# Third layer without a row norm: centred keys, gamma in the keys, variance from a matrix of the keys; token tiles in order 0, 2, 1, 3; key projection by token halves

### What does this kernel compute?

```python
def _L1_xattn_ref(p, k_v, W_k, b_k, ln_gamma, ln_beta):     # p = _layernorm(x)
    kv = k_v @ W_k.T + b_k                                  # 512 x 128
    out = jnp.einsum('bij,bjd->bid', p, kv)
    sim = jnp.einsum('bid,bjd->bij', out, kv) * 512 ** -0.5
    mu = jnp.mean(sim, axis=-1, keepdims=True)
    var = jnp.var(sim, axis=-1, keepdims=True)
    sim = (sim - mu) * jax.lax.rsqrt(var + 1e-6) * ln_gamma + ln_beta
    return jax.nn.softmax(sim, axis=-1)
...
    x = x + jnp.tanh(g_ffn[0]) * _L0_ffn_ref(_layernorm(x, axis=-1), ...)
    x = x + jnp.tanh(g_xattn[1]) * _L1_xattn_ref(_layernorm(x, axis=-1), ctx_512, ...)
    x = x + jnp.tanh(g_ffn[1]) * _L1_ffn_ref(...)           # rms norm, q, k, v of all heads, attention, MLP
```

### Which lines change?

- The row norm ahead of the third layer is gone. A constant shift of x drops out because the keys are centred, and a scale of x drops out of the layer norm over the scores but for its epsilon; that epsilon, scaled by the tile's variance, is kept (`guard`).
- gamma is multiplied into the centred keys once. The variance of the scores comes from a 128x128 matrix of the keys (`spread`): one product, one elementwise multiplication and one product with ones for each tile, in place of the squares. beta is added by VectorE in the same operation as the scale.
- Tiles go in order 0, 2, 1, 3, so that the core's own tiles are first. The adds of the gathered rows, which VectorE did in the layer before, are interleaved with the third layer; its first two tiles are turned and split inside this phase.
- Queries are projected from tiles 0 and 2 before tiles 1 and 3 are turned, and keys by halves of 256 columns, own tiles first.
- The second half of the products for the value weights moves between the tiles; scaled key weights are written once and copied.

```diff
-SIM_BANKS = (4, 5, 6, 0)
+SIM_BANKS = (4, 5, 6, 4)
+KV_TILES = (0, 2, 1, 3)
+QK_BANKS = (5, 6, 7, 4)
...
 # gpsimd of the layer before
-        for t in range(T - 1):
+        for t in KV_TILES:
             for k in range(TOP_K):
                 blocks.bring_back(pool, t, k)
-        layer_norm_scale(pool, g, 0, ln_v, rstd, nmr, g["moe_ln"], step)
-        for k in range(TOP_K):
-            blocks.bring_back(pool, T - 1, k)
-        for t in range(1, T):
-            layer_norm_scale(pool, g, t, ln_v, rstd, nmr, g["moe_ln"], step)
...
 # phase_kv, tensor
+        rows(0)
+        out(0)
+        rows(1)
+        for n in range(T):
+            spread_out(n)
+            weights(n)
+            squares(n)
+            sim(n)
+            if n + 1 < T:
+                out(n + 1)
+            if n + 2 < T:
+                rows(n + 2)
+        turn(pe, 0)
+        turn(pe, 1)
...
 # phase_kv, vector
+        def guard(n):
+            t = KV_TILES[n]
+            step(dve.bn_stats(g["stats"][:, t, :], x[:, t, :]))
+            step(dve.bn_aggr(g["mv"][:, t, :], g["stats"][:, t, :]))
+            return mark(chain, dve.tensor_scalar(var[:, t:t + 1], g["mv"][:, t, 1:2], LN_EPS, KV_EPS / KV_SCALE ** 2, ALU.add,
+                                                 ALU.mult))
+        def multiplied(n):
+            dve.wait_ge(sp_p, n + 1)
+            dve.tensor_tensor(pairs[:, n, :], bank[:, n, P:2 * P], outT[:, n, :], ALU.mult).then_inc(pr_r, 1)
+        def variance(n, guarded):
+            t = KV_TILES[n]
+            dve.wait_ge(chain.sem, guarded)
+            sq_p.wait(dve, n + 1)
+            dve.scalar_tensor_tensor(sv[:, n:n + 1], bank[:, n, 2 * P:2 * P + 1], 0.0, var[:, t:t + 1], ALU.max, ALU.add)\
+               .then_inc(sv_r, 1)
+        def scaled(n):
+            dve.wait_ge(srs_r, n + 1)
+            dve.wait_ge(sim_p, n + 1)
+            dve.scalar_tensor_tensor(z[:, n, :], bank[:, SIM_BANKS[n], :], sr[:, n:n + 1], beta[:], ALU.mult, ALU.add)\
+               .then_inc(z_r, 1)
...
+        add(0, 0)
+        add(0, 1)
+        first = guard(0)
+        add(1, 0)
+        add(1, 1)
+        second = guard(1)
+        add(2, 0)
+        multiplied(0)
+        add(2, 1)
+        variance(0, first)
+        add(3, 0)
         scaled(0)
         maximum(0)
+        third = guard(2)
+        multiplied(1)
+        variance(1, second)
+        add(3, 1)
+        mixed(0)
         scaled(1)
-        add(0)
         maximum(1)
-        stats = statistics(dve, g, 0, x_r, 1)
+        norm(0)
+        multiplied(2)
+        variance(2, third)
+        mixed(1)
         scaled(2)
-        norm(0, stats)
+        norm(1)
+        maximum(2)
+        fourth = guard(3)
+        multiplied(3)
+        variance(3, fourth)
+        part_lo(dve, 0)
+        mixed(2)
         scaled(3)
-        add(1)
-        maximum(2)
-        stats = statistics(dve, g, 1, x_r, 2)
         maximum(3)
-        norm(1, stats)
-        add(2)
-        norm(2, statistics(dve, g, 2, x_r, 3))
-        add(3)
-        norm(3, statistics(dve, g, 3, x_r, 4))
+        part_lo(dve, 1)
+        norm(2)
+        mixed(3)
+        norm(3)
...
 # phase_attention, tensor
-        pe.wait_ge(xt_l, T)
+        pe.wait_ge(xt_l, SLOTS)
         pe.wait_ge(att.wqk_l, QK_PARTS)
...
+        queries(0)
+        queries(1)
+        tile["turn"](pe, 2)
+        queries(2)
+        queries(3)
+        tile["turn"](pe, 3)
         for o in range(GB):
             pe.wait_ge(q_l, o + 1)
-            project(o, att.wk_hi, att.wk_lo, bank[:, 4 + o, :], lambda a: a, k_p)
+            project(o, att.wk_hi, att.wk_lo, bank[:, QK_BANKS[o], 0:NO], lambda a: tokens(a, 0), k_p)
+        pe.wait_ge(xt_l, T)
+        for o in range(GB):
+            pe.wait_ge(k_l, o + 1)
+            project(o, att.wk_hi, att.wk_lo, bank[:, QK_BANKS[o], 0:NO], lambda a: tokens(a, 1), k_p)
```

More of the change, by code:

```diff
@@ L443, in tensor @@
         pe.wait_ge(cst, 1)
[L444 to L447, removed]
         pe.wait_ge(sig_r, 2)
@@ L1242, in tensor @@
             blocks.down(pe, b)
-        att.wo_a(pe, bank[:, 4, 0:P])
+        pe.wait_ge(g["kv_centre"], 2)
+        blocks.x_l.wait(pe, BLOCKS)
+        for j in range(T):
+            last = pe.transpose(bank[:, 3, j * C:(j + 1) * C], kvT[:, j * P:(j + 1) * P], ident[:])
+        kv_turned.mark(last)
+        att.wo_a(pe, bank[:, 4, 0:P])
+        pe.wait_ge(g["kv_ready"], 1)
+        blocks.h_l.wait(pe, BLOCKS)
+        for j in range(T):
+            last = pe.matmul(bank[:, 5, 0:C], kv[:, j, :], kv[:, j, :], start=j == 0, stop=j == T - 1)
+        kv_turned.mark(last)
         blocks.y_r.wait(pe, BLOCKS)
-        att.value_weights(pe, bank[:, 6:8, :])
+        for m in range(2 * DC):
+            att.value_weights(pe, bank[:, 6:8, :], m)
     def vector(dve):
@@ L1315, in vector @@
         att.query_weights_lo(dve, 1)
+        kv_turned.wait(dve, 1)
+        dve.tensor_tensor(kvT[:], kvT[:], g["gamma"][:], ALU.mult).then_inc(g["kv_scaled_keys"], 1)
+        att.wo_a_by_heads(dve, bank[:, 4, 0:P])
         att.query_weights_lo(dve, 2)
-        att.wo_a_by_heads(dve, bank[:, 4, 0:P])
+        att.query_weights_lo(dve, 3)
         units.acc_r.wait(dve, 2 * T)
[L1321 to L1333, removed]
+        g["weighted"] = (w1, w2)
     return dict(sync=sync, tensor=tensor, scalar=scalar, gpsimd=gpsimd, vector=vector)
@@ L1368, in load_small, with chunks, weights_scaled @@
         sp.dma_start(self.ln2[:], i["ln2_w"]).then_inc(self.small_in, 16)
+    def chunks(self, part):
+        return [slice(c * D, (c + 1) * D) for c in range(part % 2 * DC // 2, (part % 2 + 1) * DC // 2)]
+    def weights_scaled(self, act, part, to):
+        for c, own in enumerate(self.chunks(part), part % 2 * DC // 2):
+            last = act.activation(to[:, own], self.raw[:, part // 2, own], ACT.Copy, scale=self.ln1[:, c:c + 1])
+        return last
     def query_weights_hi(self, act, part):
@@ L1375, in query_weights_hi, with key_weights_scaled, key_weights_hi @@
         act.wait_ge(self.small_in, 48)
[L1376 to L1381, removed]
+        self.weights_scaled(act, part, self.w[:, 0, :])
+        self.weights_scaled(act, part, self.raw[:, 0, :]).then_inc(self.wqk_h, 1)
+    def key_weights_scaled(self, act):
+        for part in (2, 3):
+            self.weights_scaled(act, part, self.raw[:, 1, :]).then_inc(self.k_scaled, 1)
+    def key_weights_hi(self, act, part):
+        act.wait_ge(self.k_scaled, part - 1)
+        own = slice(part % 2 * DC * D // 2, (part % 2 + 1) * DC * D // 2)
+        act.activation(self.w[:, 2, own], self.raw[:, 1, own], ACT.Copy).then_inc(self.wqk_h, 1)
     def query_weights_lo(self, dve, part):
@@ L1406, in wo_a_by_heads, with value_weights @@
         last.then_inc(self.woa_r, 1)
-    def value_weights(self, pe, banks):
+    def value_weights(self, pe, banks, n):
         wv = self.raw[:, 3, :].rearrange("p (c o) -> p c o", c=DC)
         pe.wait_ge(self.woa_r, 1)
[L1411 to L1417, removed]
+        d, m = n // DC, n % DC
+        at = d % 2 * HEADS * RK + m * GH * RK
+        last = pe.matmul(banks[:, d // 2, at:at + GH * RK], wv[:, m, d * P:(d + 1) * P], self.woa[:, m], start=True,
+                         stop=True)
+        if n % (2 * DC) == 2 * DC - 1:
+            last.then_inc(self.wu_p, 1)
     def value_weights_hi(self, act, half, banks):
@@ L1439, in phase_kv @@
     x, bank, ident, tg, kvT, kv = g["x"], g["bank"], g["ident"], g["tg"], g["kvT"], g["kv"]
[L1440 to L1446, removed]
+    beta, spread, one, blocks, chain = g["beta"], g["kv_spread"], g["kv_one"], g["blocks"], g["vector_chain"]
+    n_sc, n_bi, var = g["n_sc"], g["n_bi"], g["var"]
+    xT_hi = g["xT_hi"][:].rearrange("p (c n) -> p c n", c=DC)
+    xT_lo = g["xT_lo"][:].rearrange("p (c n) -> p c n", c=DC)
+    xrT = [g["over"](f"kv_xT{h}", [P, T // 2, N], F32, under) for h, under in enumerate(("h_hi", "h_lo"))]
+    z = g["over"]("kv_z", [P, T, N], F32, "unit_hi0")
+    pairs = g["over"]("kv_pairs", [C, T, P], F32, "unit_hi0", T * N)
     outT = g["over"]("kv_outT", [C, T, P], F32, "unit_lo0", GU)
     att.wu = g["over"]("at_wu", [P, DC, HEADS * RK], F32, "unit_lo0")
+    xn = [g["sil"][:, 0, :], g["sil"][:, 1, :], z[:, 0, :], z[:, 1, :]]
     sr = s_("kv_sim_rstd", [P, T])
@@ L1467, in sync, with normalise, turn @@
         unit_load(sp, g, MLP_FIRST)
         unit_load(sp, g, MLP_FIRST + 1)
+    def normalise(act, n):
+        t = KV_TILES[n]
+        act.wait_ge(n_v, n + 1)
+        act.activation(xn[n], x[:, t, :], ACT.Identity, bias=n_bi[:, t:t + 1], scale=n_sc[:, t:t + 1]).then_inc(n_r, 1)
+    def turn(pe, n):
+        pe.wait_ge(n_r, n + 1)
+        pe.wait_ge(sv_r, n + 1)
+        for c in range(DC):
+            last = pe.transpose(bank[:, n, c * P:(c + 1) * P], xn[n][:, c * P:(c + 1) * P], ident[:])
+        last.then_inc(nt_p, 1)
@@ new lines, in turned, with part_hi, part_lo @@
+    def turned(n):
+        t = KV_TILES[n]
```

(185 more changed lines are left out.)

136 lines of the change are left out of this document (74 added, 62 removed).

### Where does the old version spend its time?

How to read it: one execution, slowest core, us unless ns; L and a number is a source line. 1 busy time by engine, 2 the same in 40 slices (tenths; PEclk the granted TensorE clock), 3 DMA queues, 4 the chain that set the end, 5 groups by cost and what they waited for, 6 DMA issues and landing times.

```text
span 416.0 us, 5295 instructions; the slowest of 8 cores (406.1 to 416.0 us)
## 1 busy us (share of the span) xinstructions
PE 306.0 (74%) x1686; PEld 258.7 (62%) x1686; DVE 293.4 (71%) x643; ACT 228.7 (55%) x409; POOL 153.6 (37%) x314
## 2 busy tenths in 40 slices
PE   4500005599998884899676963897869989999996
PEld 1100005368886763677556832886769989999995
DVE  0899998847698995788635768441868865866654
ACT  2789994644637652566457576532065865445520
POOL 4377770525201551143115676851052110522400
PEclk9955556579999999699987595599658998999999
DMA  6899400442599999279863480588900057471001
GB/s 141 276 351 276 144 1 0 142 163 101 193 318 276 292 337 314 93 254 307 297 227 111 116 304 1 177 184 170 188 3 1 3 177 278 153 236 69 2 0 50
DMA packets 18651, 69.93 MB, mean 168 GB/s; under 512 B 3914, under 2 KB 4362, under 8 KB 14730
## 3 DMA queue, kind: packets, MB, share of 16 engines
q1 hardware_dynamic: 15792, 51.02, 39.6%
q0 software_dynamic: 2640, 17.53, 13.3%
q10 hardware_dynamic: 192, 1.05, 1.1%
HBM read 54.35 MB, written 10.49 MB: 156 GB/s over the span
## 4 chain that ended last, share of the span: by engine, by line
PE 51%; DVE 21%; DMA 11%; POOL 5%; ACT 4%; SPq 4%; issue 3%; ACTq 0%; DVEq 0%; POOLq 0%
PE bank L648 17%; DVE gr_junk L569 8%; PE bank L678 8%; PE bank L969 5%; DMA outputs_by_expert<-bl_out 5%; PE bank L1865 5%; PE bank L1016 3%; SPq L1752 3%; PE bank L1970 3%; DMA unit_raw<-in_moe_w,ro_weights_at 3%; DVE unit_lo L278 2%; POOL bl_back L930 2%; PE bank L1955 2%; PE bank L453 1%; PE bank L439 1%
## 5 line engine op out<-in xcount | busy, mean ns | idle before, releaser
L278 DVE TENSOR_TENSOR unit_lo<-unit_raw,unit_hi 128x1024 fp32r<-128x1024 f32 x65 | 86.8, 1374 | 10.0 <-ACT unit_hi L269 4.9
L269 ACT ACTIVATE unit_hi<-unit_raw 128x1024 fp32r<-128x1024 f32 x50 | 50.1, 1055 | 6.2 <-DMA unit_raw<-in_moe_w,ro_weights_at 6.2
L278 POOL TENSOR_TENSOR unit_lo<-unit_raw,unit_hi 128x1024 fp32r<-128x1024 f32 x10 | 24.7, 2473 | 59.5 <-ACT unit_hi L269 59.5
L453 PE MATMUL bank<-ident,gr_sim 128*128 128x128 f32 x32 | 6.2, 382 | 47.4 <-DVE gr_sim L591 47.4
L1035 POOL CAST unit_hi<-unit_raw 128x1024 fp32r<-128x1024 f32 x13 | 15.8, 1217 | 62.2 <-PE bank L1016 40.0
L482 ACT ACTIVATE gr_junk<-gr_sim,gr_mid 128x512 bf16<-128x512 f32 x48 | 34.6, 723 | 3.9 <-POOL gr_mid L524 1.5
L648 PE MATMUL bank<-ml_xT_hi,unit_hi 128*128 128x256 f32 x128 | 36.5, 285 | 0.0
L648 PE MATMUL bank<-ml_xT_hi,unit_lo 128*128 128x256 f32 x128 | 36.3, 284 | 0.0
L648 PE MATMUL bank<-ml_xT_lo,unit_hi 128*128 128x256 f32 x128 | 36.3, 283 | 0.0
L453 PEld LDWEIGHTS bank<-ident,gr_sim 128*128 128x128 f32 x32 | 6.0, 295 | 47.6 <-issue 47.6
L1016 PE MATMUL bank<-unit_hi,bl_hT_hi 128*128 128x512 f32 x30 | 14.2, 472 | 18.8 <-DVE bl_hT_lo L1003 18.8
(11 more groups left out here) (339 smaller groups left out, 979.4 us busy)
## 6 DMA issues: line engine op xcount, KB each, us to landing
unit_raw<-in_moe_w SPq DMA_DIRECT2D x10, 1536.0 KB, 11.9
unit_raw<-in_mlp_w SPq DMA_DIRECT2D x8, 1536.0 KB, 8.2
rows_by_expert<-bl_kept SPq DMA_DIRECT2D x1, 3840.0 KB, 28.8
bl_kept<-rows_by_expert SPq DMA_DIRECT2D x15, 256.0 KB, 6.7
outputs_by_expert<-bl_out SPq DMA_DIRECT2D x15, 256.0 KB, 4.1
at_K<-h_hi SPq DMA_DIRECT2D x8, 256.0 KB, 6.8
unit_hi<-in_values POOLq DMA_DIRECT2D x1, 1056.0 KB, 8.0
unit_lo<-in_values POOLq DMA_DIRECT2D x1, 1056.0 KB, 10.8
```

The lines of the kernel that those rows point to most:

```text
L269: act.activation(g["w_hi"][buffer_of(u)][:, part], raw[:, part], ACT.Copy).then_inc(ready, 1)
L278: return eng.tensor_tensor(g["w_lo"][buffer_of(u)][:, part], g["raw"][raw_of(u)][:, part], g["w_hi"][buffer_of(u)][:, part].bitcast(F32), ...
L453: last = pe.matmul(bank[:, t, q * P:(q + 1) * P], S[:, q, t * P:(t + 1) * P], ident[:], start=True, stop=True)
```

### How fast was the old version?

| what | us |
|---|---|
| time, median of 3 runs (lowest, highest) | 416.59 (416.52, 419.35) |
| time of the profiled execution; its span | 417.93; 416.0 |
| last store of a block's output issued | 219.16 |
| first gather issued, first gathered rows added to x | 221.44, 225.87 |
| last gathered rows added | 237.50 |
| low part of the fourth tile done, projections start | 262.1 |
| last projection of keys done | 281.8 |
| placing of keys on the SyncE queue | 282.4 to 296.1 |
| VectorE, one operation on 128x512 of this stage: add of rows, moments, gamma, maximum, exponentials onto x, low part | 0.75, 0.69, 0.74, 0.68, 0.75 to 1.47, 0.69 |
| small VectorE operations (aggregate, scale, reciprocal) | 0.14 to 0.21 each |
| one tile from scale and bias on: GpSimd 0.56 + 0.20, normalise 0.82, turn 1.13, high part 0.61, low part 0.70 | 4.0 |

### What happened to the run time?

The kernel now needs 0.88% more time.

The changed kernel takes 420.8 us (median of 20 runs, 417.94 to 428.14), the kernel before 416.55 us in the same runs (414.27 to 420.67). The ratio is 1.0088 with a 95% interval of 1.0062 to 1.0113: slower by 0.9%, about 3.7 us. Every ratio here leaves out the slow executions, in which one die ran longer than the other at a lower granted clock or the time lay over 1.5% above the kernel's fastest, and where a profiled execution was a slow one (the kernel before, and in the experiments the changed kernel with constant rows and a turn early and the last row of the table) it is compared by stages and not by its time. The profiled execution has a span of 417.6 us on its slowest core, 416.0 us before.

What follows compares the result with a forecast made beforehand. A serial chain through VectorE's work and the projections was taken to bound the kernel: start near 252 us, plus 17.3, 2.6 and 2.3, ends near 274.3, not 281.8, saving 7.5 us; predicted 409.5 us, range 405.5 to 413.5.

Steps and rivals of the forecast that it cites:

- an earlier end of the projections: End of the projections: claimed to move from 281.8 to near 274.3 us, a gain of 7.5 us.
- only shifts: After the projections: everything behind them was claimed to move earlier with them, with little taken off for waits between interleaved steps.
- The start of the projections: VectorE's order from the first add at 225.9 us: 24.4 us of work plus 1.7 of waiting, so near 252, not 262.15.
- waits for gathers: VectorE ahead of the projections: 1.7 us of waiting for gathered rows, added to 24.4 us of work.
- The length of the projections: Projections on TensorE: 144 products of 256 columns in 17.3 us, plus 2.6 and 2.3, ending near 274.3 us.
- half clock at the start: First part of the projections on TensorE: 2.6 us added for products starting at half clock.
- two turns: Turns on TensorE in between the projections' products: 2.3 us added for both.
- The fourth tile: Its low part was claimed near 260 us, its key half needing 5.8 us, so it would not bind.
- The strongest way to the other side: TensorE stays at half clock: 144 products take 31 us, projections end near 285, kernel about 420 us; over 1% slower: 0.05.

Runs made afterwards that it cites:

- the last row of the table: Second run of the changed kernel with the load of constant rows issued early, right after the fourth tile's root: ratio 0.9890 to the kernel before (0.9806 to 0.9973).

### Why was the prediction wrong?

The prediction gave 409.5 us (405.5 to 413.5), as a gain of 7.5 us by an earlier end of the projections; the kernel took 420.8 us, 0.9% more than before.

**The main cause.** The step that failed is the last: that what follows the projections "only shifts". It did not: from the last key product to the first score 13.1 us passed in the mean of the cores, where 7.3 had. A load of 2.1 MB of constant rows, which the change does not edit, is issued by GpSimd behind the norm of the last tile. The own-tiles-first order made the end of that norm later (257.0 us and not 254.1, mean of the cores) and the placing of the queries earlier (262.1 us and not 266.5), so the load, issued about 10 us ahead of the placing before, was now issued 3 us ahead of it. On the slowest core the DMAs that place the queries then landed in 7.6 us (median) instead of 3.9, those of the keys in 10.4 instead of 6.8. With this load alone issued earlier, the changed kernel took 0.989 of the kernel before (0.981 to 0.997, from two runs; three runs on another chip gave 0.987), beside 1.012 (1.006 to 1.018) with the load where it was, on the same chip; with this load alone issued later, the kernel before took 1.011 of its own time (1.006 to 1.016), and its first score came 11.9 us after the last key product. In the mean span of the eight cores the two moves are worth 5.7 and 5.2 us. With the load early in the changed kernel, that stage was back at 6.8 and 7.0 us in two executions.

The Trainium skill, "DMA: Bandwidth & Descriptors", section "Issuing engines are not separate DMA queues", says that transfers started by ScalarE, SyncE or GpSimd all run on the same 16 DMA engines and interleave there. The trace agrees: the load was on GpSimd's queue and the placing on the queues of SyncE and ScalarE, and the placing still took 3.6 to 3.7 us more for each transfer (medians), at a DMA share of 0.86 to 1.00.

**The start of the projections.** It was put at the sum of VectorE's work, 24.4 us, plus 1.7 us of waits for gathers, so near 252 us. The work was near: between the first add and the first projection the changed kernel's VectorE is busy for 23.05 us on the core that starts the projections first and 23.09 on the slowest. These are their windows, core 7 and core 1 (us, then busy time and count of PE, PEld, DVE, ACT and POOL, the granted clock, DMA share, GB/s; DVE is VectorE).

```profile
219.30:248.40 29.10, 20.63 (x104) 16.47 (x103) 23.05 (x57) 10.39 (x23) 9.88 (x13) 0.79 0.47 163
```

```profile
224.50:257.90 33.40, 19.78 (x104) 15.35 (x103) 23.09 (x57) 10.51 (x23) 8.69 (x12) 0.76 0.40 140
```

The waits were mis-sized: 6.0 us on core 7, 10.3 us on core 1 and 8.5 us in the mean of the cores, not 1.7. The kernel before already gave a sign of it: from the landing of the last rows to the projections VectorE is busy for 18.7 of 24.7 us there, and its waits are 3.4 us for GpSimd and 1.7 us for ScalarE, where the prediction read 3.4 for both together. With interleaved tiles and in-order engines, each tile still has a short chain (small product, small multiplication, small product, variance, root, scaling), and VectorE waits in it. In the mean the projections started 36.3 us after the first gather and not 30.6, 5.7 us later than forecast; before it was 41.05. About two of these microseconds lie in one place: the first own tile was turned only behind the fourth tile's products, and VectorE waited for it, 1.8 to 3.2 us on each core. With that turn put earlier, together with one earlier step of ScalarE, this wait was gone on all eight cores and the start came 2.0 us earlier in one profiled execution of each; that the time fell by it is not shown. That a busy sum is a lower bound, and not a forecast, is the lesson.

**The length of the projections.** Forecast 22.3 us, from the half clock at the start (2.6), two turns (2.3) and 144 products at 0.12 us (17.3). Measured 20.4 us in the mean. The key products cost what was forecast, 96 in 11.52 us, or 0.12 us each at the granted clock of 1.00 (2.4 GHz). The two turns took 0.44 us each in the chain, at a granted clock of 1.00, and not 1.1, which had been taken from the kernel before, where the turn ahead of the projections took 1.13 us at a granted clock of 0.50. The two windows of the projections (line 1962) on core 1 (us, busy time and count of PE and PEld, the granted clock, DMA share, GB/s):

```profile
257.91:266.89 8.98, 8.60 (x50) 8.23 (x51) 0.73 0.12 27
266.89:278.41 11.52, 11.51 (x96) 11.30 (x95) 1.00 0.97 269
```

**The fourth tile.** Its low part was to be done near 260 us and not to bind. It came at 268.2 us on the slowest core, 8 us later than forecast, and indeed did not bind TensorE: the 96 key products ran without a gap. But it was checked against TensorE alone, and what stood behind it on GpSimd was not followed.

**The strongest way to the other side.** It was named as TensorE's clock staying at half (1.2 GHz) through the projections, for 420 us. That this time fits is chance, and the mechanism is refuted: the granted clock was 0.73 over the first 9 us of the projections and 1.00 after.

So of 7.5 us expected up to the end of the projections, 3.3 came: 5.7 were lost in the start, 1.9 won back in the length, and 0.4 is left because the forecast was made on one core and these are means of eight. Then 5.7 us were lost behind it.

### What carries over to other kernels?

When work is reordered so that one stage starts earlier, list for every engine what stands behind the work that becomes later, DMA issues above all, and see what the moved transfers will meet; a load that waits for nothing of the stage belongs where the DMA engines have room (here they stood at a share of 0.00 for 12 us), and not where its engine happens to come to it. Take the busy sum of an in-order engine as a bound, and add a wait for each hand-off in the interleave. And when a change gains in its stage but not in the time, compare stage by stage in the mean of all cores: the stage that lost names the cause.

### What did the runs show that was not expected?

- The start of the projections spreads over the cores much more than before: 40.7 to 41.7 us after the first gather in the kernel before, 33.4 to 40.6 us in the changed one. On core 3 ScalarE stood idle for 5.4 us before it took the value weights out of PSUM, 4.0 us of it after TensorE had finished them, and the profile puts this down to "remote", that is to no instruction of the core:

```profile
ACT at_wu_hi L1439 <- remote: 5.4, 1, 5.4
```

  On core 1 two such waits add up to 3.8 us, 2.1 put down to "remote" and 1.7, after TensorE had finished, to "issue"; core 2 has one of 1.3 us. The kernel before shows no "remote" wait of ScalarE at this place on its eight cores, nor do its two variants or the first execution with the early load. The changed kernel has one of 1.4 us on one core when it ran again; the second execution with the early load has ScalarE idle for 4.5 and 2.7 us on two cores, and that with the early turn for 3.1 and 2.1 us on one. What they wait for was not found, and no experiment was made on it.
- On other cores (5 of the changed kernel, 1 and 3 when it ran again) the product of the output weights with A starts 1.0 to 1.5 us later in relation to the first gather than on the best core, and the turn of the first tile for the third layer is 3 us later. On core 1 the chain of waits goes back at that point to the load of the value weights' matrix, which landed at 217.42 us.
